# The first routed MLP of a layered attention model: 96-row products, the bias as a matrix row, one load of 97 rows

## The chip, the cores and the metric

The kernel runs on one core of a Trainium2 chip, in one launch. The metric is the device time of that core in microseconds. Before the change it is 2312.69 us, the median of 3 runs (2310.74 to 2312.94).

## The reference

The program is a chain of some 36 stages: 87 tokens of each of 32 sequences are chosen, and four layers follow, each with an attention and a feed-forward part. The change touches only the feed-forward part of the first layer, an MLP with 8 experts of which each token takes two:

```python
logits = _gelu(x @ w1 + b1) @ w2 + b2
routing = jax.nn.softmax(logits, axis=-1)
topv, topi = jax.lax.top_k(routing, TOP_K)              # TOP_K = 2
sparse = jnp.sum(jax.nn.one_hot(topi, E) * topv[..., None], axis=-2)
sparse = sparse / (jnp.sum(sparse, axis=-1, keepdims=True) + EPS)
z = _gelu(jnp.einsum('bsh,ehd->bsed', x, down_w) + down_b)   # 192 -> 256, 8 experts
expert_out = jnp.einsum('bsed,edh->bseh', z, up_w)           # 256 -> 192
moe_out = jnp.einsum('bseh,bse->bsh', expert_out, sparse)
return _layer_norm(x + moe_out, gamma, beta)
```

x has 32 x 87 = 2784 rows of 192 values; all is float32.

## The kernel before

The 2784 tokens lie in 128 partitions, 22 to a partition. For the first layer's feed-forward part (`l0_ffn`, L1829) the stages are these. A norm stage also issues the loads of weights for later, among them the second matrices of all experts and their first biases (`Experts.pending`, L782). `l0f_hidden` computes the hidden layer of the router on PE and ACT, while DVE quantizes weights of the next attention and SP stores the tokens as rows to DRAM for the gathers (L1885 and L1886). A router and a dispatch stage sort the 5568 (token, choice) pairs by expert into 51 tiles of 128 rows, padded so that a tile has one expert; they leave on chip the expert of each tile, the row numbers to take, the row numbers to put, and the weight of each row. Then comes the stage `l0f_mlp` (`routed_mlp_stage`, L792), and a tail stage that adds the two results of a token and normalizes (L1917).

In the MLP stage the five engines work on the 51 tiles as a pipeline, coupled by semaphores:

- SP loads the first matrix of the tile's expert from DRAM into one of 3 slots (L832 to L836), as soon as the product that used the slot is done.
- POOL gathers the tile's 128 token rows with an indirect DMA into one of 16 buffers (L852), and 12 tiles behind scatters the results with another to DRAM (L856). Both are in one loop, so a gather stands behind the scatter ahead of it.
- PE turns the rows (two transposes, L869) a tile ahead, multiplies them by the expert's first matrix (`expand`, L882 and L887), and multiplies the hidden layer of the tile before by the second matrix (`project`, L896). At each tile it waits for the slot's load.
- ACT copies the turned rows to SBUF (L945) and applies the Gelu (L963): it reads the expert's number into a register and runs one activation for each half of the 256 hidden values, with a column of the bias.
- DVE multiplies the product by the weight of each row and writes it to one of 4 result buffers (L1005), when the scatter that read the buffer last has landed.

The 192 inputs stand as 128 + 64. So that two half-depth products can run side by side, a row in DRAM has 256 columns, the 192 and the last 64 again; the row's turned copy has the last 64 in both halves of the partitions, and the first matrix of an expert is arranged on the host as 128 rows of 384 columns (`in_pairs`). Then the four products over 128 rows and four over 64 of a tile (each counted as a record in the trace) make the expansion. The load of a tile is one DMA of 128 rows of 1536 bytes.

The order of the work is written out by hand. There is no planner; each engine goes through its own list, and a stage ends for all engines at a barrier.

Other places that load rows or store them show in the trace how a DMA is carried out, and the prediction uses them: L1213 stores 87 rows of 768 bytes of the attention's output, L321 loads the input as 120 rows (`EVEN`) of 125 and L344 the other 5.

Of the kernel before, what the change touches and what calls it, by code (L numbers as in the profile page):

```python
# [16 lines left out]
ALU = mybir.AluOpType  # L17
ACT = mybir.ActivationFunctionType
# [6 lines left out]
ds = bass.ds  # L25
# [4 lines left out]
D = 192  # L30
TP = 128
KP = 96
HALVES = D // KP
# [7 lines left out]
FULL = 128  # L41
# [521 lines left out]
ROWS = TP  # L563
# [225 lines left out]
        return loads  # L789


def routed_mlp_stage(kit, what, route, ex, func, low=False, g=None, b=None, ahead=None, beside=None):  # L792

    nc = kit.nc
    T, HT, GATES, E = route.tiles, ex.HT, 2 if ex.gated else 1, ex.E
    BANKS = 2 if HT == 2 else -(-HT // 4)
    NX, NY, NW, LAG = 16, 4, 3, 12
    paired = ex.paired  # L800
# [5 lines left out]
    with kit.stage(what) as ctx:  # L806
        x = [kit.sb(ctx, f"x{u}", [ROWS, route.width]) for u in range(NX)]
        xT = [kit.sb(ctx, f"xT{u}", [K0, HALVES, ROWS]) for u in range(2)]
        w1 = [kit.sb(ctx, f"w1_{u}", [FULL, 3 * PAIRS, 128] if paired else [K0, HALVES, ex.W]) for u in range(NW)]
        nw = [kit.sb(ctx, f"nw{u}", [FULL, HALVES]) for u in range(NW)]  # L810
        gate = [kit.sb(ctx, f"gate{u}", [128, HT, ROWS]) for u in range(2)] if ex.gated else None
        hidden = [kit.sb(ctx, f"hidden{u}", [128, HT, ROWS]) for u in range(2)]
        lowered = [kit.sb(ctx, f"lowered{u}", [ROWS, D], BF16) for u in range(2)] if low else None
        y = [kit.sb(ctx, f"y{u}", [ROWS, D]) for u in range(NY)]
        turned = [kit.ps(ctx, f"turned{u}", [FULL if paired else KP, HALVES, 256]) for u in range(2)]
        first = [[kit.ps(ctx, f"first{u}_{a}", [128, BANKS, 4, ROWS]) for a in range(GATES)] for u in range(2)]
        second = [kit.ps(ctx, f"second{u}", [ROWS, 512]) for u in range(2)]
# [693 lines left out]
def in_pairs(w):  # L1511


    rest = w[..., FULL:D, :]
    half = rest.shape[-1] // 2
    return np.concatenate([w[..., 0:FULL, :], np.concatenate([rest[..., 0:half], rest[..., half:]], axis=-2)], axis=-1)
# [7 lines left out]
def host_layout(inputs):  # L1524

    a = {k: np.asarray(v) for k, v in inputs.items()}
    a["x"] = a["x"].transpose(1, 0, 2)
    for name in ("L3_attn_ln2_g", "L3_attn_ln2_b"):
        a[name + "_columns"] = in_columns(a[name])
    for name in BY_HALVES:  # L1530
        a[name] = a[name].reshape(HALVES, KP).T
    for name in ("L0_attn_ln2_g", "L0_attn_ln2_b"):
        a[name] = in_columns(a[name])
    for name in BY_TILES:
        a[name] = a[name].reshape(-1, 128).T
    for name in TURNED:
        a[name] = a[name].T
    for name in ("L0_attn_W1", "L2_ffn_in_weight"):
        a[name] = in_pairs(a[name])
    for name in ("L1_attn_bq", "L1_attn_bk"):  # L1540
        a[name + "_cols"] = a[name].reshape(HALVES, KP).T
    a["L2_attn_b_qkv_cols"] = a["L2_attn_b_qkv"][0:2 * D].reshape(2 * HALVES, KP).T
    a["L3_ffn_norm_w"] = in_columns(a["L3_ffn_norm_w"])
    a["L3_ffn_w13"] = in_pairs(a["L3_ffn_w13"].transpose(0, 2, 1))
    for name in ("L0_ffn_down", "L3_attn"):
        w, b = (name + "_w", name + "_b") if name == "L0_ffn_down" else (name + "_W1", name + "_b1")
        a[w] = in_pairs(a[w])
        a[b] = a[b].reshape(8, -1, 128).transpose(2, 0, 1)
    a["L3_ffn_w2"] = a["L3_ffn_w2"].transpose(0, 2, 1)
    a["L1_ffn_w12"] = in_pairs(np.concatenate([a.pop("L1_ffn_w1"), a.pop("L1_ffn_w2")], axis=2))  # L1550
    return {k: np.ascontiguousarray(v) for k, v in a.items()}
# [277 lines left out]
def l0_ffn(kit, H, stats, X1, l1a):  # L1829
    nc, dram = kit.nc, kit.dram  # L1830
    E, R = 8, 96
    with ExitStack() as outer:
        sb = lambda n, s: outer.enter_context(nc.sbuf_tensor("l0f_" + n, s, F32))
        coef = sb("coef", [TP, TN, E])
        route = Routing(kit, outer, "l0f", 2, True)
        ex = Experts(kit, outer, "l0f", dram["L0_ffn_down_w"], dram["L0_ffn_up_w"], b1=dram["L0_ffn_down_b"])
        gb = sb("gb", [TP, 2, D])
        early = outer.enter_context(ExitStack())
        sb2 = lambda n, s: early.enter_context(nc.sbuf_tensor("l0f_" + n, s, F32))
        XT = sb2("xT", [KP, HALVES, WIDTH])  # L1840
        w1, rb1, w2, rb2 = sb2("w1", [KP, HALVES, R]), sb2("b1", [R, 1]), sb2("w2", [R, E]), sb2("b2", [TP, E])
        hT = sb2("hT", [R, WIDTH])
        arrived, loads = pending(kit, "l0f_load", [
            (w1[:], dram["L0_ffn_w1"].rearrange("(k r) w -> r k w", k=HALVES)),
            (rb1[:], dram["L0_ffn_b1"].rearrange("(r a) -> r a", a=1)), (w2[:], dram["L0_ffn_w2"]),
            (rb2[:], dram["L0_ffn_b2"].partition_broadcast(TP)),
            (gb[:, 0, :], dram["L0_ffn_gamma"].partition_broadcast(TP)),
            (gb[:, 1, :], dram["L0_ffn_beta"].partition_broadcast(TP))])
        norm_stage(kit, H, TP, dst=X1, dst_t=XT, stats=stats, after=[arrived, l1a.arrived],
                   loads=loads + l1a.loads + ex.pending())  # L1850
        with kit.stage("l0f_hidden") as ctx:
            G = 8
            W = WIDTH // G
            p_h = [kit.ps(ctx, f"p_h{u}", [R, 512]) for u in range(SLOTS)]
            product_done, hidden_done, saved = (kit.sem(ctx, n) for n in ("product_done", "hidden_done", "saved"))
            chain, maxed, reduced = (kit.sem(ctx, n) for n in ("chain", "maxed", "reduced"))
            wide = kit.sb(ctx, "wide", [128, 4])
            block = ctx.enter_context(nc.Block(no_gpsimd_drain=True))

            @block.vector  # L1860
            def _(dve):
                link, v = Chain(dve, chain), nc.vector
                link(v.memset(wide[:], 0.0))
                for j in range(4):
                    link(v.tensor_reduce(wide[0:KP, j:j + 1], l1a.wf[:, j], AX.XY, ALU.max, apply_absolute_value=True))
                dve.sem_inc(maxed, 1)
                dve.wait_ge(reduced, 1)
                link(v.tensor_scalar(l1a.raw_w, l1a.w_max, 1.0 / QMAX, None, ALU.mult))
                link(v.tensor_scalar(l1a.s_w, l1a.raw_w, 1e-8, None, ALU.max))
                link(v.reciprocal(l1a.inv_w, l1a.s_w))  # L1870
                for j in range(4):
                    link(v.tensor_scalar(l1a.wf[:, j], l1a.wf[:, j], l1a.inv_w[0:KP, j:j + 1], MAGIC, ALU.mult, ALU.add))
                    link(v.tensor_scalar(l1a.W[:, j], l1a.wf[:, j], -MAGIC, None, ALU.add))
                link(v.tensor_copy(l1a.qb[:, 3, :], l1a.rows[:, 3, :]))

            @block.gpsimd
            def _(pool):
                pool.wait_ge(maxed, 1)
                nc.gpsimd.partition_all_reduce(l1a.w_max, wide[:], 128, RMAX).then_inc(reduced, 1)  # L1879
                pool.wait_ge(reduced, 1)  # L1880

            @block.sync
            def _(sp):
                rows = route.rows.rearrange("(p i) d -> p i d", i=TN)
                sp.dma_start(rows[:, :, 0:D], X1[:]).then_inc(saved, 16)  # L1885
                sp.dma_start(rows[:, :, D:2 * FULL], X1[:, :, FULL:D]).then_inc(saved, 16)  # L1886
                sp.wait_ge(saved, 32)

            @block.tensor
            def _(pe):  # L1890
                for g in range(G):
                    if g >= SLOTS:
                        pe.wait_ge(hidden_done, g - SLOTS + 1)
                    for k in range(HALVES):
                        ins = nc.tensor.matmul(p_h[g % SLOTS][:, 0:W], w1[:, k, :],
                                               XT[:, k, g * W:(g + 1) * W], start=(k == 0), stop=(k == 1))
                    ins.then_inc(product_done, 1)

            @block.scalar
            def _(act):  # L1900
                for g in range(G):
                    act.wait_ge(product_done, g + 1)
                    nc.scalar.activation(hT[:, g * W:(g + 1) * W], p_h[g % SLOTS][:, 0:W], ACT.Gelu,
                                         bias=rb1[:, 0:1]).then_inc(hidden_done, 1)
                act.wait_ge(hidden_done, G)

        router_stage(kit, "l0f_router", [hT], [w2[:]], rb2[:], coef, "two", picks=route.picks)
        early.close()
        dispatch_stage(kit, route, coef_of=coef)
        routed_mlp_stage(kit, "l0f_mlp", route, ex, ACT.Gelu)  # L1910
        l0f_tail_stage(kit, route, X1, H, gb, stats, l1a.x_max)


# [1917 lines left out]
```

## Time and profile before

| what | us |
|---|---|
| median of 3 runs | 2312.69 |
| the profiled execution, its span | 2358.7 |
| MLP stage `l0f_mlp` in it, first gather to next stage | 535.2 to 697.8 |
| PE busy in the whole span | 1698.8 |
| DVE busy | 1290.5 |
| ACT busy | 1022.7 |
| POOL busy | 343.4 |

The profiled execution has no time of its own beside its span; it is 46.0 us above the median. Busy times of engines overlap. [...] A "packet" is one contiguous piece that a DMA engine moves, and the last thing that an engine does for a DMA is a packet of 4 bytes that counts up a semaphore.

### The profile page before, as it was taken

To read this page: it belongs to the slowest core of one execution; us is meant where nothing else is said; L and a number is where in the kernel's file an instruction comes from. 1 tells how busy PE (TensorE), PEld (TensorE's weight loads), DVE (VectorE), ACT (ScalarE), POOL (GpSimd) and SP (SyncE) were. 2 spreads that over 40 slices of the span, in tenths; PEclk is the share of its full clock that TensorE was granted. 3 is DMA by queue.
4 is the path that set the end of the run, shared out by engine and by line. 5 is a ranking of instruction groups with operands and counts; after the bars stand their busy time and mean duration, and the time that the engine had idled before them with its cause. 6 is when DMAs were issued, how large, how long until landed. Compare 5 with 4: busy or idle time off the path is not lost. (4 is left out here: it accounts for less than half of the span.)

```text
span 2358.7 us, 35978 instructions
## 1 busy us (share of the span) xinstructions
PE 1698.8 (72%) x12150; PEld 1375.5 (58%) x12166; DVE 1290.5 (55%) x2688; ACT 1022.7 (43%) x2115; POOL 343.4 (15%) x415
## 2 busy tenths in 40 slices
PE   3588879856760489966499686664893698469995
PEld 2265657745650355545489563443683598369995
DVE  6588963361137879968622468997316211642223
ACT  4466753312234568865112147873322254312221
POOL 0000000006640000001143100000000342034431
PEclk9799979977885589986699797775996699689998
DMA  3200000214450000000466300000004453446775
GB/s 85 71 18 19 21 23 9 49 50 128 136 164 16 2 7 7 5 1 12 140 214 212 108 4 8 7 4 1 13 1 127 135 179 118 130 139 223 223 218 191
DMA packets 137245, 189.82 MB, mean 80 GB/s; under 512 B 51661, under 2 KB 111213, under 8 KB 137069
## 3 DMA queue, kind: packets, MB, share of 16 engines
q1 hardware_dynamic: 116289, 146.91, 20.3%
q0 software_dynamic: 15360, 36.72, 5.4%
q10 hardware_dynamic: 5420, 3.91, 0.6%
q8 instruction: 103, 1.69, 0.3%
q14 instruction: 73, 0.60, 0.1%
HBM read 150.21 MB, written 33.68 MB: 78 GB/s over the span
## 5 line engine op out<-in xcount | busy, mean ns | idle before, releaser
L989 DVE TENSOR_TENSOR 36_l3f_mlp_hidden<-36_l3f_mlp_gate,36_l3f_mlp_first 128x512 f32<-128x512 f32 x51 | 35.1, 688 | 185.0 <-ACT 36_l3f_mlp_gate L967 101.0
L882 PE MATMUL 36_l3f_mlp_first<-36_l3f_mlp_xT,36_l3f_mlp_w 128*128 128x128 f32 x816 | 101.5, 278 | 1.8 <-issue 1.8
L1245 PE MATMUL 2_performer_p_u<-perf_proj,2_performer_yT 128*87 128x512 f32 (+1 forms) x204 | 94.1, 605 | 10.6 <-DVE 2_performer_arg L1406 9.5
L882 PEld LDWEIGHTS 36_l3f_mlp_first<-36_l3f_mlp_xT,36_l3f_mlp_w 128*128 128x128 f32 x816 | 96.9, 195 | 2.1 <-issue 2.1
L1005 DVE TENSOR_SCALAR 9_l0f_mlp_y<-9_l0f_mlp_second,l0f_routing_weight 128x192 f32<-128x192 f32 x51 | 20.4, 416 | 142.0 <-PE 9_l0f_mlp_second L896 64.4
L967 ACT ACTIVATE 36_l3f_mlp_gate<-36_l3f_mlp_first 128x512 f32<-128x512 f32 x51 | 30.5, 597 | 136.4 <-PE 36_l3f_mlp_first L887 127.4
L1003 DVE TENSOR_TENSOR 32_l3a_mlp_y<-32_l3a_mlp_second,l3a_experts_b_rows 128x192 f32<-128x192 f32 x29 | 10.4, 358 | 136.7 <-issue 106.3
L896 PE MATMUL 36_l3f_mlp_second<-l3f_experts_w,36_l3f_mlp_hidden 128*128 x408 | 81.0, 342 | 0.0
L989 DVE TENSOR_TENSOR 22_l1f_mlp_hidden<-22_l1f_mlp_gate,22_l1f_mlp_first 128x512 f32<-128x512 f32 x29 | 19.9, 687 | 105.8 <-ACT 22_l1f_mlp_gate L967 78.2
L963 ACT ACTIVATE 32_l3a_mlp_hidden<-32_l3a_mlp_first,l3a_experts_b_cols 128x128 f32<-128x128 f32 x174 | 48.1, 377 | 65.5 <-PE 32_l3a_mlp_first L887 47.6
L2618 ACT ACTIVATE l1a_p<-14_pla_f,l1a_recip 128x87 int16<-128x87 f32 x272 | 71.7, 354 | 9.2 <-DVE l1a_recip L2693 9.2
L856 POOL DMA_INDIRECT l3f_results<-36_l3f_mlp_y,l3f_routing_put x51 | 50.2, 984 | 136.2 <-DVE 36_l3f_mlp_y L1005 136.2
L896 PEld LDWEIGHTS 36_l3f_mlp_second<-l3f_experts_w,36_l3f_mlp_hidden 128*128 128x128 f32 x408 | 66.0, 192 | 6.5 <-issue 0.5
L1245 PEld LDWEIGHTS 2_performer_p_u<-perf_proj,2_performer_yT 128*87 128x87 f32 x204 | 33.3, 177 | 60.2 <-issue 57.6
L896 PE MATMUL 32_l3a_mlp_second<-l3a_experts_w,32_l3a_mlp_hidden 128*128 x348 | 66.0, 341 | 2.6 <-ACT 32_l3a_mlp_hidden L963 2.6
L896 PE MATMUL 9_l0f_mlp_second<-l0f_experts_w,9_l0f_mlp_hidden 128*128 x204 | 53.5, 391 | 19.7 <-issue 15.9
L963 ACT ACTIVATE 9_l0f_mlp_hidden<-9_l0f_mlp_first,l0f_experts_b_cols 128x128 f32<-128x128 f32 x102 | 32.0, 363 | 71.9 <-PE 9_l0f_mlp_first L887 44.8
L930 ACT ACT_TABLE_LOAD x4 | 5.1, 1283 | 133.4 <-PEq L605 92.9
L896 PEld LDWEIGHTS 32_l3a_mlp_second<-l3a_experts_w,32_l3a_mlp_hidden 128*128 128x128 f32 x348 | 57.4, 194 | 6.9 <-issue 3.7
L887 PE MATMUL 36_l3f_mlp_first<-36_l3f_mlp_xT,36_l3f_mlp_w 64*128 64x128 f32 x816 | 60.2, 286 | 0.5 <-issue 0.3
L882 PE MATMUL 22_l1f_mlp_first<-22_l1f_mlp_xT,22_l1f_mlp_w 128*128 128x128 f32 x464 | 58.6, 280 | 1.0 <-issue 0.9
L1879 POOL PARTITION_ALL_REDUCE l1a_mx<-6_l0f_hidden_wide x1 | 0.4, 387 | 404.5 <-issue 404.5
(914 smaller groups left out, 4964.0 us busy)
## 6 DMA issues: line engine op xcount, KB each, us to landing
36_l3f_mlp_w<-in_L_ffn_w_dram SPq DMA_DIRECT2D x51, 768.0 KB
22_l1f_mlp_w<-in_L_ffn_w_dram SPq DMA_DIRECT2D x29, 768.0 KB
32_l3a_mlp_w<-in_L_attn_W_dram SPq DMA_DIRECT2D x29, 576.0 KB
9_l0f_mlp_w<-in_L_ffn_down_w_dram SPq DMA_DIRECT2D x51, 192.0 KB
l3a_experts_w<-in_L_attn_W_dram SPq DMA_DIRECT2D x8, 576.0 KB
l1a_blocks<-l1a_qkb SPq DMA_DIRECT2D x192, 5.4 KB, 1.8
l1f_experts_w<-in_L_ffn_w_dram SPq DMA_DIRECT2D x8, 384.0 KB, 6.1
l2a_blocks<-l2a_qkb SPq DMA_DIRECT2D x192, 5.4 KB, 1.8
```

Of the source, the lines that this page charges most:

```text
L856: nc.gpsimd.indirect_dma_start(route.results, to(i), y[i % NY][:], None).then_inc(put[i % NY], 16)
L882: nc.tensor.matmul(to(t + a * PAIRS), of[:, t + a * PAIRS, :], at[:, 0, :], start=(t == 0), stop=True, skip_group_check=True)
L887: ins = nc.tensor.matmul(to(t + a * PAIRS), of[rows, 2 * PAIRS + t, :], at[rows, 1, :], start=False, stop=True, skip_group_check=True)
L896: ins = nc.tensor.matmul(second[j % 2][:, 0:D], hidden[j % 2][:, t, :], ex.w2[:, ds(expert[j], 1), t, :].rearrange("p a w -> p (a w)"), st ...
L930: nc.scalar.preload_act_table(func)
L963: ins = nc.scalar.activation(out[:, t], src[:, t // PAIRS, t % PAIRS, :], func, bias=ex.b1_cols[:, ds(e, 1), t])
L967: nc.scalar.activation(out[:], src[:, 0, 0:HT, :], func).then_inc(done, 1)
L989: v.tensor_tensor(hidden[j % 2][:], gate[j % 2][:], first[j % 2][1][:, 0, 0:HT, :], ALU.mult).then_inc(hidden_done, 1)
L1003: ins = v.tensor_tensor(y[i % NY][:], of, ex.b2_rows[:, ds(e, 1), :].rearrange("p a w -> p (a w)"), ALU.add)
L1005: ins = v.tensor_scalar(y[i % NY][:], of, route.weight[:, i:i + 1], None, ALU.mult)
L1245: ins = t.matmul(p_u[:, k, 0:(EIGHT - h) * M], yT[b % 2][:, k, :], proj[:, h:EIGHT, :].rearrange("p h m -> p (h m)"), start=True, stop=True)
L2618: ins = a(P[:, j, n, :], f[j % 2][:, n * NT:(n + 1) * NT], ACT.Copy, scale=recip[:, j, n:n + 1])
```

## The change

A new function `biased_mlp_stage` takes the place of `routed_mlp_stage` for this MLP alone. The 192 inputs stand as 96 + 96. The turned rows have 97 partitions, of which the last holds ones, set once by DVE; the first matrix of an expert is arranged on the host as 97 rows of 512 columns, two halves of 96 rows side by side and the bias in row 97 of the first half. A tile's load is one DMA of 97 rows of 2048 bytes. A tile's expansion has four products, over 97 and 96 rows. The Gelu is one activation over 256 columns without a bias and without the register. There are 8 result buffers. The rows in DRAM have 192 columns and are stored by one DMA, and the load of the bias columns goes.

```diff
+        xT = [kit.sb(ctx, f"xT{u}", [KP + 1, HALVES, ROWS]) for u in range(2)]
+        w1 = [kit.sb(ctx, f"w1_{u}", [KP + 1, HALVES, HT * 128]) for u in range(NW)]
...
+                sp.dma_start(w1[j % NW][:].rearrange("r k w -> r (k w)"), ex.w1[ds(e, 1)]
+                             .rearrange("a r w -> (a r) w")).then_inc(loaded[j % NW], 16)
...
+                for t in range(HT):
+                    for k in range(HALVES):
+                        n = KP + 1 if k == 0 else KP
+                        ins = nc.tensor.matmul(first[j % 2][:, t, 0:ROWS],
+                                               w1[j % NW][0:n, k, t * 128:(t + 1) * 128],
+                                               xT[j % 2][0:n, k, :], start=(k == 0), stop=(k == 1))
...
+                    nc.scalar.activation(hidden[i % 2][:], first[i % 2][:, :, 0:ROWS], func).then_inc(hidden_done, 1)
...
+            for u in range(2):
+                v.memset(xT[u][KP:KP + 1], 1.0).then_inc(ones_set, 1)
...
+    bias = a.pop("L0_ffn_down_b")
+    down = np.zeros((8, KP + 1, HALVES * bias.shape[1]), np.float32)
+    down[:, 0:KP] = a["L0_ffn_down_w"].reshape(8, HALVES, KP, -1).transpose(0, 2, 1, 3).reshape(8, KP, -1)
+    down[:, KP, 0:bias.shape[1]] = bias
+    a["L0_ffn_down_w"] = down
...
-        route = Routing(kit, outer, "l0f", 2, True)
-        ex = Experts(kit, outer, "l0f", dram["L0_ffn_down_w"], dram["L0_ffn_up_w"], b1=dram["L0_ffn_down_b"])
+        route = Routing(kit, outer, "l0f", 2, True, paired=False)
+        ex = Experts(kit, outer, "l0f", dram["L0_ffn_down_w"], dram["L0_ffn_up_w"])
...
-                sp.dma_start(rows[:, :, 0:D], X1[:]).then_inc(saved, 16)
-                sp.dma_start(rows[:, :, D:2 * FULL], X1[:, :, FULL:D]).then_inc(saved, 16)
-                sp.wait_ge(saved, 32)
+                sp.dma_start(rows, X1[:]).then_inc(saved, 16)
+                sp.wait_ge(saved, 16)
...
-        routed_mlp_stage(kit, "l0f_mlp", route, ex, ACT.Gelu)
+        biased_mlp_stage(kit, "l0f_mlp", route, ex, ACT.Gelu)
```

The waits of the new stage are those of the old one: SP's on the slot, PE's on the gather, the turned copy, the load, the hidden layer and the result, POOL's on the turned tile and on the result. PE waits once more, ahead of its first tile, for the ones.

## Rows read from the trace of the kernel before

**Rows 1.** The cores: span, mean granted TensorE clock.

```profile
core 0: 2358.7 us, clock 0.840
```

**Rows 2.** Windows of the MLP stage: us; PE, PEld, DVE, ACT, POOL busy; PEclk; DMA; GB/s.

```profile
535.10:671.00 135.90, 102.42 (x568) 81.45 (x568) 14.95 (x38) 38.91 (x120) 86.11 (x89) 0.82 0.48 137
671.00:697.80 26.80, 21.26 (x146) 17.66 (x146) 5.43 (x14) 10.65 (x35) 13.06 (x14) 1.00 0.41 122
```

**Rows 3.** Groups by line, 535 to 697.8: xcount, busy us, mean ns, idle before.

```profile
L856 POOL DMA_INDIRECT l0f_results<-9_l0f_mlp_y,l0f_routing_put x51 | 49.7, 974 | 46.3 <-DVE 9_l0f_mlp_y L1005 34.9 <-issue 11.3
L852 POOL DMA_INDIRECT 9_l0f_mlp_x<-l0f_rows,l0f_routing_take x51 | 49.5, 971 | 46.5 <-POOLq L106 31.2 <-issue 14.6 <-PE 9_l0f_mlp_turned L869 0.6
L882 PE MATMUL 9_l0f_mlp_first<-9_l0f_mlp_xT,9_l0f_mlp_w 128*128 128x128 f32 x204 | 38.1, 317 | 10.9 <-ACT 9_l0f_mlp_xT L945 9.8 <-issue 1.1
L963 ACT ACTIVATE 9_l0f_mlp_hidden<-9_l0f_mlp_first,l0f_experts_b_cols 128x128 f32<-128x128 f32 x102 | 32.0, 363 | 71.9 <-PE 9_l0f_mlp_first L887 44.8 <-issue 13.6 <-remote 11.3
```

**Rows 4.** Timeline of the first tiles: start us, us, engine line [idle before].

```profile
544.29 0.92 PE L896 MATMUL 9_l0f_mlp_second<-l0f_experts_w,9_l0f_mlp_hidden 128*128 x4
553.81 0.74 DVE L1005 TENSOR_SCALAR 9_l0f_mlp_y<-9_l0f_mlp_second,l0f_routing_weight 128x192 f32<-128x192 f32 x2 [21.54 <-remote]
```

**Rows 5.** DMA of the stage: packets, MB, share of 16 engines; and SP's load.

```profile
q0 software_dynamic: 4896, 11.70, 24.8%
q1 hardware_dynamic: 7344, 10.03, 21.6%
9_l0f_mlp_w<-in_L_ffn_down_w_dram SPq DMA_DIRECT2D x51, 192.0 KB
```

**Rows 6.** DMA, 117 to 121: one store of 87 rows.

```profile
DMA packets 90, 0.07 MB, mean 17 GB/s; under 512 B 3, under 2 KB 90, under 8 KB 90
```

**Rows 7.** DMA, 542.6 to 545.3: one weight load.

```profile
q1 hardware_dynamic: 144, 0.20, 21.4%
```

**Rows 8.** DMA, 336.9 to 341: two loads.

```profile
DMA packets 768, 0.57 MB, mean 138 GB/s; under 512 B 32, under 2 KB 768, under 8 KB 768
l0a_x<-l0a_rows SPq DMA_DIRECT2D x1, 480.0 KB, 4.0
l0a_x<-l0a_rows SPq DMA_DIRECT2D x1, 72.0 KB
```

**Rows 9.** The page's DMA queue of ACT.

```profile
q10 hardware_dynamic: 5420, 3.91, 0.6%
```

**Rows 10.** Windows with the 87-row store and with a large transfer.

```profile
118.40:118.95 0.55, 0.10 (x1) 0.13 (x2) 0.55 (x1) 0.51 (x3) 0.00 (x0) 1.00 0.20 70
702.00:705.00 3.00, 0.00 (x0) 0.00 (x0) 2.65 (x5) 0.00 (x0) 0.00 (x0) 0.50 1.03 405
```

**Rows 11.** DMA in 40 slices, 535 to 537.5.

```profile
GB/s 0 0 0 0 0 0 0 0 0 0 0 0 0 0 0 0 0 0 0 0 0 0 74 49 74 123 74 25 172 147 295 295 344 369 418 402 262 254 246 221
```

**Rows 12.** Timeline of the stage's end.

```profile
690.77 0.61 PE L882 MATMUL 9_l0f_mlp_first<-9_l0f_mlp_xT,9_l0f_mlp_w 128*128 128x128 f32 x4
694.89 0.96 POOL L856 DMA_INDIRECT l0f_results<-9_l0f_mlp_y,l0f_routing_put  x1 [0.55 <-DVE 9_l0f_mlp_y L1005]
697.80 4.56 DVE L1964 TENSOR_TENSOR H<-H,l0f_gb 128x4224 f32<-128x4224 f32 x1 [3.18 <-PEq L806]
```

**Rows 13.** Timeline around the rows' store, and its DMAs.

```profile
470.27 0.61 SPq L1885 DMA_DIRECT2D l0f_rows<-l0f_x  x1
470.94 5.07 SPq L1886 DMA_DIRECT2D l0f_rows<-l0f_x  x1
480.34 0.26 DVE L1874 COPY l1a_qb<-l1a_rows 128x192 f32<-128x192 f32 x1
482.67 1.28 ACT L1609 ACT_TABLE_LOAD   x1 [2.09 <-PEq L1851]
l0f_rows<-l0f_x SPq DMA_DIRECT2D x1, 2112.0 KB, 9.4
l0f_rows<-l0f_x SPq DMA_DIRECT2D x1, 704.0 KB, 11.3
```

More of the change, by code:

```diff
@@ L789, in pending, with biased_mlp_stage, _, turn @@
         return loads
+def biased_mlp_stage(kit, what, route, ex, func):
+    nc = kit.nc
+    T, HT, E = route.tiles, ex.HT, ex.E
+    NX, NY, NW, LAG = 16, 8, 3, 12
+    with kit.stage(what) as ctx:
+        x = [kit.sb(ctx, f"x{u}", [ROWS, D]) for u in range(NX)]
+        xT = [kit.sb(ctx, f"xT{u}", [KP + 1, HALVES, ROWS]) for u in range(2)]
+        w1 = [kit.sb(ctx, f"w1_{u}", [KP + 1, HALVES, HT * 128]) for u in range(NW)]
+        hidden = [kit.sb(ctx, f"hidden{u}", [128, HT, ROWS]) for u in range(2)]
+        y = [kit.sb(ctx, f"y{u}", [ROWS, D]) for u in range(NY)]
+        turned = [kit.ps(ctx, f"turned{u}", [KP, HALVES, 256]) for u in range(2)]
+        first = [kit.ps(ctx, f"first{u}", [128, HT, 256]) for u in range(2)]
+        second = [kit.ps(ctx, f"second{u}", [ROWS, 512]) for u in range(2)]
+        gathered = [kit.sem(ctx, f"gathered{u}") for u in range(NX)]
+        put = [kit.sem(ctx, f"put{u}") for u in range(NY)]
+        loaded = [kit.sem(ctx, f"loaded{u}") for u in range(NW)]
+        ones_set, turned_done, xT_ready, first_done, hidden_done, second_done, y_done = (
+            kit.sem(ctx, n) for n in ("ones_set", "turned_done", "xT_ready", "first_done", "hidden_done", "second_done",
+                                      "y_done"))
+        block = ctx.enter_context(nc.Block(no_gpsimd_drain=True))
+        take = lambda j: bass.IndirectOffsetOnAxis(route.take[:, j:j + 1], 0)
+        to = lambda j: bass.IndirectOffsetOnAxis(route.put[:, j:j + 1], 0)
+        @block.sync
+        def _(sp):
+            for j in range(T):
+                e = sp.value_load(route.expert[0:1, j:j + 1], min_val=0, max_val=E - 1)
+                if j >= NW:
+                    sp.wait_ge(first_done, j - NW + 1)
+                sp.dma_start(w1[j % NW][:].rearrange("r k w -> r (k w)"), ex.w1[ds(e, 1)]
+                             .rearrange("a r w -> (a r) w")).then_inc(loaded[j % NW], 16)
+        @block.gpsimd
+        def _(pool):
+            for j in range(T + LAG):
+                if j < T:
+                    if j >= NX:
+                        pool.wait_ge(turned_done, j - NX + 1)
+                    nc.gpsimd.indirect_dma_start(x[j % NX][:], None, route.rows, take(j)).then_inc(gathered[j % NX], 16)
+                i = j - LAG
+                if i >= 0:
+                    pool.wait_ge(y_done, i + 1)
+                    nc.gpsimd.indirect_dma_start(route.results, to(i), y[i % NY][:], None).then_inc(put[i % NY], 16)
+            for u in range(NY):
+                pool.wait_ge(put[u], 16 * len(range(u, T, NY)))
+        @block.tensor
+        def _(pe):
+            def turn(j):
+                pe.wait_ge(gathered[j % NX], 16 * (j // NX + 1))
+                if j >= 2:
+                    pe.wait_ge(xT_ready, j - 1)
+                for k in range(HALVES):
+                    ins = nc.tensor.transpose(turned[j % 2][:, k, 0:ROWS], x[j % NX][:, k * KP:(k + 1) * KP], kit.ident[:])
+                ins.then_inc(turned_done, 1)
+            def expand(j):
+                pe.wait_ge(xT_ready, j + 1)
+                pe.wait_ge(loaded[j % NW], 16 * (j // NW + 1))
+                if j >= 2:
+                    pe.wait_ge(hidden_done, j - 1)
+                for t in range(HT):
+                    for k in range(HALVES):
+                        n = KP + 1 if k == 0 else KP
+                        ins = nc.tensor.matmul(first[j % 2][:, t, 0:ROWS],
+                                               w1[j % NW][0:n, k, t * 128:(t + 1) * 128],
+                                               xT[j % 2][0:n, k, :], start=(k == 0), stop=(k == 1))
+                ins.then_inc(first_done, 1)
+            def project(j, e):
+                pe.wait_ge(hidden_done, j + 1)
+                if j >= 2:
+                    pe.wait_ge(y_done, j - 1)
+                for t in range(HT):
+                    ins = nc.tensor.matmul(second[j % 2][:, 0:D], hidden[j % 2][:, t, :],
+                                           ex.w2[:, ds(e, 1), t, :].rearrange("p a w -> p (a w)"), start=(t == 0),
+                                           stop=(t == HT - 1))
+                ins.then_inc(second_done, 1)
+            expert = {}
+            pe.wait_ge(ex.loaded, ex.loads)
+            pe.wait_ge(ones_set, 2)
+            turn(0)
+            for j in range(T):
+                expert[j] = pe.value_load(route.expert[0:1, j:j + 1], min_val=0, max_val=E - 1)
+                if j + 1 < T:
+                    turn(j + 1)
+                expand(j)
+                if j >= 1:
+                    project(j - 1, expert[j - 1])
+            project(T - 1, expert[T - 1])
+        @block.scalar
+        def _(act):
+            nc.scalar.preload_act_table(func)
+            for j in range(T + 1):
+                if j < T:
+                    act.wait_ge(turned_done, j + 1)
+                    if j >= 2:
+                        act.wait_ge(first_done, j - 1)
+                    nc.scalar.activation(xT[j % 2][0:KP], turned[j % 2][:, :, 0:ROWS], ACT.Copy).then_inc(xT_ready, 1)
+                i = j - 1
+                if i >= 0:
+                    act.wait_ge(first_done, i + 1)
+                    if i >= 2:
+                        act.wait_ge(second_done, i - 1)
+                    nc.scalar.activation(hidden[i % 2][:], first[i % 2][:, :, 0:ROWS], func).then_inc(hidden_done, 1)
+        @block.vector
+        def _(dve):
+            v = nc.vector
+            for u in range(2):
+                v.memset(xT[u][KP:KP + 1], 1.0).then_inc(ones_set, 1)
+            for i in range(T):
+                dve.wait_ge(second_done, i + 1)
+                if i >= NY:
+                    dve.wait_ge(put[i % NY], 16 * (i // NY))
+                v.tensor_scalar(y[i % NY][:], second[i % 2][:, 0:D], route.weight[:, i:i + 1], None,
+                                ALU.mult).then_inc(y_done, 1)
@@ L1544, in host_layout @@
     a["L3_ffn_w13"] = in_pairs(a["L3_ffn_w13"].transpose(0, 2, 1))
[L1545 to L1548, printed above, removed]
+    bias = a.pop("L0_ffn_down_b")
[3 more added lines that the diff above has]
+    a["L0_ffn_down_w"] = down
+    a["L3_attn_W1"] = in_pairs(a["L3_attn_W1"])
+    a["L3_attn_b1"] = a["L3_attn_b1"].reshape(8, -1, 128).transpose(2, 0, 1)
     a["L3_ffn_w2"] = a["L3_ffn_w2"].transpose(0, 2, 1)
```

## The prediction

> **What bounds the kernel now.** I first read the cores' line: one core, span 2358.7 us [rows 1], the profiled execution's own time. It is 46.0 us above the 2312.69 us median of the plain runs, so sums are made against 2358.7 and only differences are carried to the median. The change touches the L0 routed MLP and one store two stages ahead of it, so the next view is that stage in windows of time: the gathers start at 535.1 and the next stage starts at 697.8, so 162.7 us for 51 tiles, 3.2 us each [rows 2]. PE is busy 102.42 of the first 135.90 us and POOL 86.11 [rows 2]; neither is full. The grouped lines then show POOL's two instructions of a tile, a scatter of 974 ns and a gather of 971 ns, 51 of each [rows 3], and the idle time ahead of them: 14.6 + 11.3 us of issue, and 34.9 us in which a scatter waits for DVE's y [rows 3]. 49.7 + 49.5 + 25.9 are 125.1 us, 2.45 a tile, and with the 34.9 they make 160.0 of the 162.7: POOL is the chain of the stage. The late y is not DVE's work (0.74 us for two): the first projection is issued at 544.29 and takes 0.92, yet DVE's first two results begin at 553.81 [rows 4], 8.6 us later, while POOL issues gathers without a pause. Once the gathers end, PE sets the pace. The weight loads of SP, one of 192 KB a tile, take 21.6% of the DMA engines [rows 5] and nobody waits for them. This is the view that matters for the change.
>
> **The change part by part.**
>
> *The weight load.* Before, a tile's load has 128 rows of 1536 B (196,608 B). After, it has 97 rows of 2048 B (198,656 B): 96 rows of weights and the row with the bias, in one DMA. The bytes are the same within 1%, so what matters is over how many DMA engines they go. The packet counts tell: a DMA moves its rows and one 4-byte packet for each engine that took part. A load of 128 rows has 144 packets, 128 + 16 [rows 7]. A load of 5 times 128 rows of 768 B and one of 96 together have 768 packets, 640 + 96 + 32, again 16 each [rows 8]. The store of 87 rows has 90 packets, of which 3 are under 512 B [rows 6]: 3 engines, and 87 = 3 x 29. The four loads of 120 partitions on ACT's queue (L321) agree with 15: of the page's 5420 packets of that queue [rows 9], 5216 are rows (4 x 480 of the input, 4 broadcasts of 128, 2784 of the output) and 204 are left for the 13 DMAs, 4 x 15 + 9 x 16; with 16 engines for all it would be 208. So the engine count here is the largest divisor of the row count up to 16 (128 and 96: 16; 120: 15; 87: 3). 97 is a prime. I therefore take the new load to go through one engine, all of its 198,656 B.
>
> [...]
>
> What one engine moves: the 87-row store keeps 3 engines at 70 GB/s, 23.3 each, with 768 B packets, and a stretch with all 16 busy moves 405 GB/s, 25.3 each, with 4608 B packets [rows 10]. Per packet that is 33.0 ns and 182.1 ns; the line through both gives 82.6 ns for 2048 B, and 97 x 82.6 = 8.0 us a load. The bounds are 7.85 us (all at 25.3 GB/s) and, from the load in this very stage beside gathers and scatters, 10.03 MB in 21.6% of 16 x 162 us, 17.9 GB/s, 11.1 us [rows 5].
>
> [...]
>
> The one engine also carries its sixteenth of the gathers and scatters. They took 24.8% of 162 us now, 0.79 us a tile for 224 KB [rows 5]; with rows of 192 columns 192 KB, so 0.68 us at the same rate and 0.50 at 24.8 GB/s; I take 0.6. The bounds of the term are 0 (wholly overlapped) and 0.68. Together 8.6 us a tile. That exceeds POOL's 2.45, so the loads become the chain of the stage. Three slots mean up to three loads are queued on SP's ring; they stand behind one another on the same engine, so neither more slots nor an earlier issue helps. The new order of waits: PE waits for the load at each tile, ACT and DVE wait for PE, POOL for y; SP waits at its slot and nothing else stands behind it.
>
> *The sum of the stage.* First packets of the loads now pass about 1.4 us after 535.0 [rows 11]: 536.4. 51 x 8.6 = 438.6 gives 975.0, and 0.4 us for completion to reach PE (an estimate, near POOL's issue gap of 25.9 / 102 = 0.25 [rows 3]). [...] The end is at 983.7 where it was 697.8: +285.9 us. By the bounds of rate: 7.85 + 0 gives +248, 11.1 + 0.68 gives +448.
>
> *Products over 96/97 rows.* Before, a tile's expansion has 4 records of 128 rows (317 ns mean) [rows 3] and 4 of 64 rows; after, 8 like the former. At full clock a group of four takes 0.61 us [rows 12], so 8 come to about 1.0 against the present 1.0: at most 0.3 us a tile either way, and beside 8.6 us of load it is on the path only once, in the tail. Cover gone (loads quick), it would still lie behind POOL.
>
> *One activation a tile, no register read, 8 result buffers, gathers a quarter smaller, memset of ones.* ACT loses one of 102 activations of 363 ns [rows 3] a tile and a register read, so some 0.3 us a tile; ACT is busy 38.91 of 135.90 us [rows 2] and waits for PE, so nothing, bounds 0 and -0.3 us in the tail. y's buffers: one of the four is used again some 10 us after its scatter, and a scatter lands within 2.9 us, since the last is issued at 694.89 and the next stage, which waits for it, starts at 697.80 [rows 12]; nothing, bounds 0 and -35 us if all of POOL's wait for y were due to it [rows 3], which the lateness at the first results [rows 4] speaks against, as no buffer is reused there. All of these are beside the loads now. The memset and PE's wait for it end in the first 4 us, before the first gather lands: nothing.
>
> *The rows' store.* Before, the second DMA (704 KB, landing 11.3 us after its issue at 470.94) ends that stage: 482.2, and ACT starts the next at 482.67; DVE is done at 480.60 [rows 13]. After, the first alone lands at about 470.27 + 9.4 = 479.7 and DVE's work ends the stage: -1.6 us. The bias load ahead of it, one small DMA of many, hidden: 0, at best -0.5.
>
> *Total.* +285.9 - 1.6 = +284.3: 2643 us in a profiled execution. Carried to the median, 2312.7 + 284.3 = 2597. The late y [rows 4] can be the profiler's doing (46.0 us between profile and median must come from somewhere); without it the stage before would be up to 34.9 us shorter, and a stage set by loads has no such discount, so between 0 and 34.9 us are to be added. I add 3, near the profile as it stands: **2600 us**.
>
> **The rivals.**
> *A, on the other side: the load spreads over 16 engines all the same* (by bytes, not by rows). For it: the DRAM side is one contiguous piece. Against it: so it is for the 87-row store's destination, and that took 3. Then a load lands in some 2 us as now, POOL stays the chain, and only the store's -1.6 and, if the eight buffers or fewer ACT instructions free the late y, up to -34.9 remain: 2276 to 2311, likeliest 2308. It decides at about 2.5 us a load.
> *B, the one engine moves as slowly as the 16 do beside gathers*: 11.1 to 11.8 us a tile, +412 to +446: about 2740. Against it: the gathers now come at a third of their rate.
> *C, each load pays its start anew*, queue or not, at most the 1.4 us from the stage's start to the first packets [rows 11]: 10.0 us a tile, +71 more: 2671. Against it: three loads are queued.
> *D, gathers wholly overlapped and packets cheaper than the line*: the fastest slice of 16 engines is 418 GB/s [rows 11], 26.1 each, 7.6 us a tile, -51: 2549. Against it: a slice is 0.06 us, and the longer stretches are slower.
>
> **How the numbers follow.** Main forecast 0.70 (own range 2555 to 2655), A 0.07, B 0.05, C 0.08, D 0.10. 2530 to 2680 holds the main, D and C, with some allowance for rates between their rows. Within 0.2% (4.6 us) is what a measurement of this kernel can't tell from no change: A gives faster 0.05, same 0.02; slower 0.93.
>
> **What would show it.** In the changed kernel's DMA view a load has 98 packets (97 + 1); the stage lasts some 449 us; the DMA engines' busy share there is near 1/16 plus the gathers'; PE's idle time before the expand product is ended by the DMA of w1, 50 times some 6 us; the clock is near 0.50; POOL's wait is for y nearly all of the time. It is wrong if a load has 113 packets, if the stage stays under 170 us, or if PE's idle time there is ended by gathers; the step of the rate is wrong if the loads follow at other than 8.6 us.

## The result and the profile after

The changed kernel takes 2626.6 us (median of 4 runs, 2623.54 to 2628.83) against 2312.82 us: a ratio of 1.135, 95% interval 1.1335 to 1.1366. The forecast was 2600 us with 2530 to 2680, and the mechanism it named is what the trace shows.

The cores' line and two windows of the MLP stage, all of the time with gathers and 17.0 us out of it (columns as in [rows 2]):

```profile
core 0: 2624.9 us, clock 0.793
527.30:880.00 352.70, 149.34 (x560) 128.78 (x560) 16.84 (x41) 32.62 (x83) 87.66 (x90) 0.58 0.15 48
560.60:577.60 17.00, 7.52 (x30) 6.49 (x29) 0.84 (x2) 1.55 (x5) 3.91 (x4) 0.50 0.15 46
```

Of the four engines none is half busy. In the 17.0 us the granted clock of PE is at 0.50, with PE working 7.5 us of them; over the longer window its mean is 0.58. The DMA view of the stage (queue: packets, MB, share of 16 engines; then the issue of the loads), which answers to [rows 5] and [rows 7]:

```profile
q0 software_dynamic: 4864, 10.01, 7.6%
q1 hardware_dynamic: 4998, 10.13, 6.0%
9_l0f_mlp_w<-in_L_ffn_down_w_dram SPq DMA_DIRECT2D x51, 194.0 KB
```

4998 packets are 51 x 98: the 97 rows and one completion, a packet of 4 bytes behind the last row; in the first two loads the slot's semaphore counts up 0.47 to 0.48 us after it begins. All loads together keep 6.0% of 16 engines busy, which is one engine (6.25%) almost without a pause. The bytes are those of before. The timeline of PE shows the pace this sets, three successive expansions 8.53 and 8.52 us apart:

```profile
566.85 2.05 PE L861 MATMUL 9_l0f_mlp_first<-9_l0f_mlp_xT,9_l0f_mlp_w 97*128 97x128 f32 x8 [4.71 <-issue]
575.38 2.04 PE L861 MATMUL 9_l0f_mlp_first<-9_l0f_mlp_xT,9_l0f_mlp_w 97*128 97x128 f32 x8 [4.77 <-issue]
583.90 0.55 PE L861 MATMUL 9_l0f_mlp_first<-9_l0f_mlp_xT,9_l0f_mlp_w 97*128 97x128 f32 x1 [4.77 <-issue]
```

The 30 intervals in the middle of the stage have a mean of 8.51 us, the last nine, when no gathers are left, 8.21. In the groups by line, POOL now waits for y, as forecast, and the scatter's and gather's own durations are what they were in [rows 3]; PE's idle time before the expansion is put down to "issue" but for two waits, though it is the load that is late:

```profile
L838 POOL DMA_INDIRECT l0f_results<-9_l0f_mlp_y,l0f_routing_put x51 | 49.6, 973 | 327.8 <-DVE 9_l0f_mlp_y L914 327.8
L834 POOL DMA_INDIRECT 9_l0f_mlp_x<-l0f_rows,l0f_routing_take x51 | 49.5, 971 | 46.1 <-POOLq L106 30.9 <-issue 15.2
L861 PE MATMUL 9_l0f_mlp_first<-9_l0f_mlp_xT,9_l0f_mlp_w 97*128 97x128 f32 x204 | 71.4, 454 | 242.8 <-issue 230.9 <-DMA 9_l0f_mlp_w<-in_L_ffn_down_w_dram 11.9
L903 ACT ACTIVATE 9_l0f_mlp_hidden<-9_l0f_mlp_first 128x256 f32<-128x256 f32 x51 | 19.6, 384 | 329.0 <-PE 9_l0f_mlp_first L861 329.0
```

The end of the stage, for [rows 12]:

```profile
963.94 2.04 PE L861 MATMUL 9_l0f_mlp_first<-9_l0f_mlp_xT,9_l0f_mlp_w 97*128 97x128 f32 x8 [4.86 <-issue]
972.18 4.56 DVE L2092 TENSOR_TENSOR H<-H,l0f_gb 128x4224 f32<-128x4224 f32 x1 [3.18 <-PEq L800]
```

From the first gather at 528.06 to this instruction of DVE it is 444.1 us; in the first profile of the kernel before it was 162.6 (535.16 to 697.80).

### The profile page after: what moved, and what is told of

The parts are those of the page before. It is cut to its first block and busy times, and to the rows that moved or that the text cites. A ratio compares the mean times of both kernels' runs of the same rounds, so it can differ in the third digit from the quotient of the medians.

```text
span 2624.9 us, 35686 instructions
## 1 busy us (share of the span) xinstructions
PE 1764.4 (67%) x12166; PEld 1435.6 (55%) x12166; DVE 1298.1 (49%) x2690; ACT 1013.7 (39%) x2064; POOL 343.2 (13%) x415
## 5 line engine op out<-in xcount | busy, mean ns | idle before, releaser
L861 PE MATMUL 9_l0f_mlp_first<-9_l0f_mlp_xT,9_l0f_mlp_w 96*128 96x128 f32 (+1 forms) x408 | 104.4, 437 | 242.8 <-issue 230.9
L861 PEld LDWEIGHTS 9_l0f_mlp_first<-9_l0f_mlp_xT,9_l0f_mlp_w 96*128 96x128 f32 (+1 forms) x408 | 90.8, 328 | 262.4 <-issue 262.4
L903 ACT ACTIVATE 9_l0f_mlp_hidden<-9_l0f_mlp_first 128x256 f32<-128x256 f32 x51 | 19.6, 384 | 329.0 <-PE 9_l0f_mlp_first L861 329.0
L838 POOL DMA_INDIRECT l0f_results<-9_l0f_mlp_y,l0f_routing_put x51 | 49.6, 973 | 327.8 <-DVE 9_l0f_mlp_y L914 327.8
L871 PE MATMUL 9_l0f_mlp_second<-l0f_experts_w,9_l0f_mlp_hidden 128*128 x204 | 75.6, 527 | 0.0
L871 PEld LDWEIGHTS 9_l0f_mlp_second<-l0f_experts_w,9_l0f_mlp_hidden 128*128 128x128 f32 x204 | 60.6, 335 | 0.0
```

Source lines behind the costliest of these rows:

```text
L838: nc.gpsimd.indirect_dma_start(route.results, to(i), y[i % NY][:], None).then_inc(put[i % NY], 16)
L861: ins = nc.tensor.matmul(first[j % 2][:, t, 0:ROWS], w1[j % NW][0:n, k, t * 128:(t + 1) * 128], xT[j % 2][0:n, k, :], start=(k == 0), stop ...
L871: ins = nc.tensor.matmul(second[j % 2][:, 0:D], hidden[j % 2][:, t, :], ex.w2[:, ds(e, 1), t, :].rearrange("p a w -> p (a w)"), start=(t = ...
```

## The experiments

The theory: a DMA of SP's or ACT's queue goes over as many engines as the largest divisor of its row count up to 16, and 97 rows go over one. Rivals: the cost lies in another part of the change; a load goes by bytes; each load pays a start of its own.

**The bias row apart.** The changed kernel, with the load of a tile in two DMAs:

```diff
-                sp.dma_start(w1[j % NW][:].rearrange("r k w -> r (k w)"), ex.w1[ds(e, 1)]
+                sp.dma_start(w1[j % NW][0:KP].rearrange("r k w -> r (k w)"), ex.w1[ds(e, 1), 0:KP]
                              .rearrange("a r w -> (a r) w")).then_inc(loaded[j % NW], 16)
+                sp.dma_start(w1[j % NW][KP:KP + 1, 0, :], ex.w1[ds(e, 1), KP:KP + 1, 0:HT * 128]
+                             .rearrange("a r w -> (a r) w")).then_inc(loaded[j % NW], 16)
...
-                pe.wait_ge(loaded[j % NW], 16 * (j // NW + 1))
+                pe.wait_ge(loaded[j % NW], 32 * (j // NW + 1))
```

> The changed kernel, but each tile's load is two DMAs: the 96 rows of weights, and the bias row by itself. Theory (a DMA goes over as many engines as the largest divisor of its row count up to 16; 97 gives one): 96 rows go over 16 engines, a load lands in 2 to 3 us and is hidden again, the MLP stage is 130 to 161 us long with POOL as its chain, and the time 2276 to 2315 us, so at least 310 us less than the changed kernel. Rival (the cost lies in the 97-row products, in the turned copy or in the 192-column rows): the stage stays near 443 us and the time near 2625.

Measured: 2315.44 us (12 runs) against 2314.74 for the kernel before on the same chip, a ratio of 1.0001 (0.9985 to 1.0017). The whole of the 314 us is gone, with all other parts of the change in place; the time is 0.4 us above the expected range, less than its runs differ among themselves. Its stage takes 131.9 us (531.18 to 663.12). The DMA view of the stage and POOL's waits:

```profile
q1 hardware_dynamic: 5814, 10.08, 26.9%
q0 software_dynamic: 4870, 10.02, 25.7%
```

```profile
POOL 9_l0f_mlp_x L836 <- issue: 14.3, 47, 0.3
POOL l0f_results L840 <- issue: 13.7, 45, 0.3
POOL l0f_results L840 <- DVE 9_l0f_mlp_y L916: 0.9, 3, 0.3
```

5814 = 51 x (96 + 16 + 1 + 1). POOL waits for y 0.9 us in all; it issues its 102 DMAs one behind the other and that is the stage.

**The kernel before, with a load of 127 rows and one of 1.**

```diff
-    LOADS = (1 if paired else HALVES) + row_b1 + (ex.nw is not None)
+    LOADS = (1 + (what == "l0f_mlp") if paired else HALVES) + row_b1 + (ex.nw is not None)
...
-                    sp.dma_start(w1[u][:].rearrange("r t w -> r (t w)"), ex.w1[ds(e, 1)]
-                                 .rearrange("a r w -> (a r) w")).then_inc(loaded[u], 16)
+                    cuts = ((0, 127), (127, 128)) if what == "l0f_mlp" else ((0, 128),)
+                    for lo, hi in cuts:
+                        sp.dma_start(w1[u][lo:hi].rearrange("r t w -> r (t w)"), ex.w1[ds(e, 1), lo:hi]
+                                     .rearrange("a r w -> (a r) w")).then_inc(loaded[u], 16)
```

> The kernel before the change, with nothing altered but the MLP stage's load of 128 rows, issued as two DMAs of 127 rows and of 1 row. Theory: 127 is a prime, so 195,072 B go over one engine at 25 GB/s, 7.8 us, with gathers of 256 columns 8.3 to 8.6 us a tile: 2605 to 2630 us, as slow as the changed kernel, with none of the change's other parts. Rival (the other parts of the change cost the time, or the engine count follows the DRAM side's contiguous bytes): 2310 to 2320 us.

Measured: 2621.61 us (2 runs), 1.1321 (1.1288 to 1.1355) times the kernel before. One prime row count, in a kernel without any part of the change, costs 307 us. The stage's DMA view, to be held against [rows 5]:

```profile
q1 hardware_dynamic: 6630, 10.03, 6.1%
```

6630 = 51 x (127 + 1 + 1 + 1), where the load of 128 rows had 51 x 144 = 7344. The DMA of one row beside it is not what costs: the run before this one has such a DMA too, in the time of the kernel before.

**106, 111 and 98 rows.** The changed kernel with zeros below the bias row, in DRAM and in the slot, still one DMA a tile (here 106):

```diff
-        w1 = [kit.sb(ctx, f"w1_{u}", [KP + 1, HALVES, HT * 128]) for u in range(NW)]
+        w1 = [kit.sb(ctx, f"w1_{u}", [106, HALVES, HT * 128]) for u in range(NW)]
...
-    down = np.zeros((8, KP + 1, HALVES * bias.shape[1]), np.float32)
+    down = np.zeros((8, 106, HALVES * bias.shape[1]), np.float32)
```

> The changed kernel with the expert's matrix padded by the host from 97 to 106 rows (rows 98 to 106 are zeros that no product reads), one load of 106 rows. Theory: 106 = 2 x 53, so two engines with 53 packets of 2048 B each, 53 x 82 ns = 4.35 us, and 0.3 to 0.6 of gathers and scatters: 4.65 to 4.95 us a tile in place of 8.5, 51 times 3.55 to 3.85 us less, so 2430 to 2446 us; a load has 106 + 2 packets. Rival 1 (one engine whenever 16 does not divide the rows, or a cost by bytes): 9% more than 8.0 us a load, 2660 us. Rival 2 (rows are dealt out evenly to 16 engines and the cost lies elsewhere): unchanged, 2625 us.

> The changed kernel with the matrix padded to 111 = 3 x 37 rows. Theory: three engines with 37 packets of 2048 B, 37 x 82.6 ns = 3.06 us, and 0.5 of gathers and scatters as in the kernels of 97 rows (8.51) and of 106 rows (4.88): 3.56 us a tile, still over POOL's 2.56, so 51 x (8.51 - 3.56) = 252 us under the changed kernel, 2374 us (2364 to 2386). Rival (the third engine is not used, 111 rows go over 1): 2690 us.

> The changed kernel with the matrix padded from 97 to 98 rows (the last is zeros that no product reads), still one DMA a tile. Theory: 98 = 14 x 7, so 14 engines with 7 packets each and 112 packets a load; it lands in 2 to 3 us, POOL is the chain, and the time is that of the kernel before within 5 us, 2308 to 2318: one row more in the load takes off the 313 us. Rival (the cost grows with bytes, or the divisor has to be near 16): 2380 us or more.

Measured: 2441.39 us with 106 rows (2 runs), 2375.85 with 111 (2 runs), 2314.97 with 98 (12 runs), the last a ratio of 0.9991 (0.9973 to 1.0009) to the kernel before. All three are inside what was expected, and no rival's time is met. The queue of the loads in the three stages, 106, 111 and 98 rows in this order:

```profile
q1 hardware_dynamic: 5508, 11.07, 11.3%
```

```profile
q1 hardware_dynamic: 5814, 11.59, 16.2%
```

```profile
q1 hardware_dynamic: 5712, 10.24, 27.3%
```

By load that is 108, 114 and 112 packets, so 2, 3 and 14 completions. The expansions follow each other in 4.91 us with 106 rows and 3.59 with 111 (means of 30 intervals). With 53, 37 and, in the changed kernel, 97 packets on one engine, the steps are 81.8 ns a packet (8.51 - 4.91 over 44) and 82.5 (4.91 - 3.59 over 16), and what is left is about 0.55 us a tile. The changed kernel's own profile has the price without that rest: from 549 to 555 us nothing but loads moves, and 73 rows and one completion pass in 6.0 us, 82.2 ns a row, with the end of one load and the start of the next among them. So no start of a load shows: in the packed trace the first row of a load begins 5 to 6 ns after the completion of the load ahead, 50 times out of 50. The 0.55 is put down to the gathers and scatters; in the last nine intervals, with the scatters alone, the step is 8.21 and not 8.51. With 106 rows the profile puts PE's idle time before the expansion down to ACT's copy 30 times (31.1 us) and to issue 19 times (43.9 us); the step does not go by PE all the same, since it stays at 4.85 and 4.89 us where the eight products fall from 2.04 to 1.13 us (tiles at 599.99 and 604.84). With 98 rows POOL waits for y 1.2 us in all, and the stage is 132.0 us again.

**Six slots in place of three.** One number in the changed kernel:

```diff
-    NX, NY, NW, LAG = 16, 8, 3, 12
+    NX, NY, NW, LAG = 16, 8, 6, 12
```

> The changed kernel with 6 slots for the loads in place of 3. Theory (one engine is busy without a pause): no change, 2622 to 2631 us. Rival (each load pays a start of its own, up to 1.4 us, because only three can be queued): 0.5 to 1.4 us a tile less, 2555 to 2601 us.

Measured: 2623.27 us (2 runs), and again 8.51 us from one expansion to the next. From a load's issue to its expansion it is 25.5 us here and 23.3 with three slots (means of 30 tiles): an issue 2.2 us earlier changes nothing. The queue got hardly longer. The fourth load, for which a slot is free from the start, is issued 12.86 us after the first (14.33 with three slots), and a mean of 3.3 loads (3.0) stand issued and unused when an expansion begins. What holds SP back is not shown, nor what a longer queue would do. No start of a load is left to hide, since its first row begins 5 to 6 ns after the completion ahead of it in this run too.

**Two queues.** In the changed kernel SP loads the first 256 columns of the 97 rows and ACT the other 256, and PE waits for both:

```diff
-                sp.dma_start(w1[j % NW][:].rearrange("r k w -> r (k w)"), ex.w1[ds(e, 1)]
+                sp.dma_start(w1[j % NW][:, 0, :], ex.w1[ds(e, 1), :, 0:HT * 128]
                              .rearrange("a r w -> (a r) w")).then_inc(loaded[j % NW], 16)
...
+                pe.wait_ge(other[j % NW], 16 * (j // NW + 1))
...
+            def half(j):
+                e = act.value_load(route.expert[0:1, j:j + 1], min_val=0, max_val=E - 1)
+                nc.scalar.dma_start(w1[j % NW][:, 1, :], ex.w1[ds(e, 1), :, HT * 128:2 * HT * 128]
+                                    .rearrange("a r w -> (a r) w")).then_inc(other[j % NW], 16)
...
```

> The changed kernel with the load of 97 rows cut by columns into two DMAs of 97 x 1024 B, one issued by SP and one by ACT, on two queues. Theory (what counts is the engine, and both queues give a prime row count to the same one): 194 packets of 1024 B at 43 ns, 8.3 us and 0.5 for the gathers, 8.8 us a tile, 2630 to 2645 us. Rival (each queue or each DMA gets an engine of its own): 4.2 + 0.5 us a tile, 2420 to 2440 us.

Measured: 2656.23 us (2 runs), 11 us above the range of the theory, which misses here, and far from the rival's. The two queues in the stage, and two successive expansions:

```profile
q1 hardware_dynamic: 4998, 5.07, 3.1%
q10 hardware_dynamic: 4998, 5.07, 3.1%
```

```profile
601.42 2.04 PE L863 MATMUL 9_l0f_mlp_first<-9_l0f_mlp_xT,9_l0f_mlp_w 97*128 97x128 f32 x8 [5.42 <-DMA 9_l0f_mlp_w<-in_L_ffn_down_w_dram]
610.59 2.05 PE L863 MATMUL 9_l0f_mlp_first<-9_l0f_mlp_xT,9_l0f_mlp_w 97*128 97x128 f32 x8 [5.62 <-DMA 9_l0f_mlp_w<-in_L_ffn_down_w_dram]
```

Each queue has 98 packets a load, and their share together is that of one engine, 6.2%. With an engine for each, a tile would follow in some 4.7 us, as the rival has it; at 9.17 us both queues' loads go to the same one. The miss is in the price of a packet: 9.17 us less 0.55 over 194 packets are 44.4 ns for 1024 B, not 43. From 556 to 560 us, when nothing but these loads moves, 89 packets pass in 4.0 us, 44.9 ns each. Here the profile does name the load as what ended PE's idle time.

**Eight result buffers in the kernel before, and the kernel before once more.**

```diff
-    NX, NY, NW, LAG = 16, 4, 3, 12
+    NX, NY, NW, LAG = 16, 8 if what == "l0f_mlp" else 4, 3, 12
```

> The kernel before the change with 8 result buffers in place of 4 in this MLP stage and nothing else. Theory (a result buffer is free long before it is used again): the same time within 3 us, 2310 to 2316. Rival (POOL's 34.9 us of waiting for y come from too few result buffers): 15 to 35 us less. The run also gives a second profile of what is in effect the kernel before: if its span lies near 2313, the 46 us of the first profile above the median were that execution's own; if near 2359, a profile of this kernel is longer than its plain runs.

> The kernel before the change, unaltered, profiled once more. Theory (the late results of DVE in the first profile were that execution's own): the MLP stage is 130 us long as in the kernel with 8 result buffers, POOL's wait for DVE's y is under 3 us, and the span is 2305 to 2325 us. Rival (with 4 result buffers a profiled execution always has the late results): the stage is 155 us or longer and the span 2350 to 2365 us.

Measured: with eight buffers 2318.24 us (12 runs), a ratio of 1.0012 (0.9996 to 1.0027) to 2314.74 on the same chip, stage 132.0 us and span 2313.1. The time is 3.5 us longer, not the 3 allowed, but not clear of noise, and none of the rival's 15 to 35 us came off. The unaltered kernel, profiled again: one time of 2315.63 us, stage 133.7. Its span, its groups of POOL and DVE and its DMA, for [rows 1], [rows 3] and [rows 5]:

```profile
core 0: 2313.4 us, clock 0.843
L856 POOL DMA_INDIRECT l0f_results<-9_l0f_mlp_y,l0f_routing_put x51 | 49.7, 975 | 17.3 <-issue 13.7 <-DVE 9_l0f_mlp_y L1005 3.6
L852 POOL DMA_INDIRECT 9_l0f_mlp_x<-l0f_rows,l0f_routing_take x51 | 49.5, 971 | 46.1 <-POOLq L106 30.9 <-issue 14.0 <-PE 9_l0f_mlp_turned L869 1.2
L1005 DVE TENSOR_SCALAR 9_l0f_mlp_y<-9_l0f_mlp_second,l0f_routing_weight 128x192 f32<-128x192 f32 x51 | 21.3, 418 | 112.1 <-DMA l0f_results<-9_l0f_mlp_y,l0f_routing_put 81.6 <-PE 9_l0f_mlp_second L896 30.6
q0 software_dynamic: 4849, 11.61, 28.6%
q1 hardware_dynamic: 7344, 10.03, 27.2%
```

POOL's wait for y is 3.6 us, not 34.9 (under 3 and a stage of 130 had been expected; the span is inside its range). So the 46.0 us of the first profile above the median were that one execution's own. 28.9 of them lay in this stage (162.6 less 133.7). DVE's group in the first profile, to be held against the one above:

```profile
L1005 DVE TENSOR_SCALAR 9_l0f_mlp_y<-9_l0f_mlp_second,l0f_routing_weight 128x192 f32<-128x192 f32 x51 | 20.4, 416 | 142.0 <-PE 9_l0f_mlp_second L896 64.4 <-remote 42.8 <-issue 34.8
```

With ACT's, 66.5 us of idle time in that stage are put down to "remote", a releaser that no other profile here names. What stands behind it, and so what made DVE's results late, is not settled.

## Why the prediction was right

*The engine count.* The step that decides: four row counts in the trace of before gave the largest divisor up to 16, a prime was the extension. The runs confirm it at 97, 127, 106, 111 and 98 rows by packet counts and by time. An engine's 4-byte packet shows for indirect DMAs too: the 4896 packets of [rows 5] are 102 DMAs of 48, and 16 of the 48 are of 4 bytes, so each of the 16 engines has a part in every gather and scatter; that the parts are equal is an estimate. A packet isn't always one contiguous piece, though: the 128 rows of 1024 B of a gather go as 32 packets of 4096 B. In the run with two queues two loads of 97 rows from two queues shared one engine (9.17 us a tile, 6.2% of 16 engines); which engine it is, no run shows.

*The queue.* The prediction has up to three loads queued one behind another on one engine, with nothing to gain from more slots or an earlier issue. The trace of the changed kernel shows it: 98 packets of one load, then 98 of the next, never mixed, and the first row of a load 5 to 6 ns behind the completion ahead; a load is issued 23.3 us before its expansion, and one is used every 8.51. Six slots left the step at 8.51 us. That the loads are the chain of the stage and not POOL's 2.45 us a tile shows in POOL's wait for y, 327.8 us in place of 34.9 [rows 3].

*The price.* 82.6 ns a packet from the line through two row sizes: measured 81.8 to 82.5 (2048 B in 82 ns are 25 GB/s), so a load is 8.0 us. The line holds less well at 1024 B (44.4 against 43). The gathers' and scatters' share, taken as 0.6 between 0 and 0.68: 0.55 by what is left over in the three row counts, and gathers alone 0.30 (8.51 less 8.21). A tile at 8.51 where 8.6 was forecast. For the tail of the stage the sum adds 8.3 us (983.7 less 975.4), an estimate of the author's that no run shows; in its place the runs showed 7.03 us before, at a granted clock of 1.00 [rows 2, rows 12], and 8.24 after (963.94 to 972.18), at 0.50. The 0.4 us from a load's completion to PE was 0.6 in the first two loads. The stage in the profile: 444.1 us, forecast 448.6. The start was mis-sized the other way: the first expansion begins 12.4 us after the first gather (528.06 to 540.41), where the sum has 10.3, and the second 10.0 us later. Both loads go beside POOL's first gathers; whether these are the reason was not tested.

*The waits.* PE is idle 49 times for 4.7 us on average before the expansion where some 6 of 8.6 was said: PE at a granted clock of 0.50 was busy 3.8 us of the 8.5 (7.52 for two tiles). That is under the load and costs nothing. The forecast also had the load's DMA named as what ends this idle time; the profile names it twice, and in the run with two queues 51 times.

*The other edits at nothing.* Right together: with 96 + 1 or 98 rows they make 1.0001 and 0.9991 of the time before. One reason was wrong. The text said that a result buffer is free long before it is used again; in the second profile of the kernel before DVE's idle time ahead of its results is ended by the scatter's landing for 81.6 of 112.1 us. It costs nothing all the same, since POOL needs the results only some tiles later and waits 3.6 us.

*The rows' store.* Not shown. The forecast was -1.6 us from its stage. From the store's issue to the next stage's first ACT instruction it was 12.4 us in the first profile [rows 13] and 13.95 in the second; with one DMA it was 11.7 in the changed kernel but 13.97 with 98 rows, where the last activations of the router's hidden layer, which begin at 482.77, end the stage:

```profile
482.77 0.55 ACT L2031 ACTIVATE l0f_hT<-6_l0f_hidden_p_h,l0f_b 96x352 f32<-96x352 f32 x1 [0.63 <-PE 6_l0f_hidden_p_h L2023]
483.80 1.28 ACT L1738 ACT_TABLE_LOAD   x1 [0.49 <-PEq L1980]
```

The second profile of the kernel before ends this stage in the same way, with activations up to 483.26, when the store had landed (470.46 + 11.2 = 481.7). So the reading that the store ends the stage held for the first profile and not for this one.

*The carry to the median*, the term that was mis-sized. The prediction saw that the late y could be the first profile's own, up to 34.9 us, and added 3 "near the profile as it stands". It was that profile's own: 28.9 us in this stage. With 28.9 in place of 3 the forecast would have been 2626, and 2626.6 was measured. That it fits to 1 us is in part luck: the sum's stage was 4.5 us too long, and its 1.6 us from the store are not shown. Between profiles the stage grew by 310.4 us (444.1 less 133.7) and the time by 313.8 from median to median. The part-to-whole check that was at hand and was not used: POOL's own 125.1 us against a stage of 162.7, in a profile 46.0 us over the median.

None of the kernels run here is faster than the kernel before. After the load is repaired POOL's 102 indirect DMAs, one each 1.28 us (with 96 + 1 rows, 600.28 to 605.40), are the stage, and nothing in the change takes one of them away.

## What to carry to other kernels

Before a tile gets one more row, divide. In the loads here 128 and 96 rows had 16 engines and 98 rows 14, and the stage took 131.9 to 133.7 us, the first profile of the kernel before apart; 111 rows had three (3.59 us a tile), 106 two (4.91), and the primes 97 and 127 one (444.1 us for the stage with 97; 2626.6 and 2621.61 us for the whole). A row of zeros more (98 for 97, 2314.97 us) or the odd row in a DMA of its own (2315.44) took that back. Where each row is one packet, as in the loads here, the count of packets less the count of rows told how many engines a DMA used, also where its time was hidden (112 less 98 is 14). When a profiled execution lies well above the median, look for the stage that holds the difference before sums are made against it, or profile once more.

## What had not been expected of the hardware

That two loads of 97 rows, issued by SP and by ACT at once, share one engine was expected; that they are slower than one load was so too, but not by how much: 9.17 us a tile against 8.51 by one queue with packets of twice the size (44.4 ns for 1024 B, 82 for 2048 B). And one execution of an unaltered kernel held 28.9 us more in a stage with gathers and scatters than a second one of the same kernel.
